# Attention inside a small vision tower: score groups of two units instead of three, ring places waited for one unit at a time

### What does this kernel compute?

```python
h = tok(x)                                             # (8, 3138, 128)
q, k, v = heads(layernorm(h) @ Wqkv.T + bqkv)          # 8 heads of 16
q, k = rope(q), rope(k)
attn = softmax(einsum('bhqd,bhkd->bhqk', q, k) * HEAD_DIM ** -0.5)
out = einsum('bhqk,bhkd->bhqd', attn, v)
h = h + merge(out) @ Wproj.T + bproj
# one expert chosen for each image from the mean of its normalised tokens
scores = softmax(mean(layernorm(h), axis=1) @ Wg + bg)
h = h + gate * (layernorm(h) @ We[idx] + be[idx])
```

### What does the change do?

The group has a size of its own, `GU = 2` units, where it was the number of slots. A head has 39 groups of two units. The three slots and the ring of six stay, and so do the unit's size and the order of the matmuls inside a unit or a strip. The scores still run three units ahead, so group i issues units 2i + 3 and 2i + 4, and then `pv` for the strips that units up to 2i + 1 complete. The places of the background pieces are translated from the old groups to the new by `group_of`, and the piece of the following image stands before the last unit of its group, as it did. ScalarE now waits before every unit for the strips that reach into the ring place it is about to write, where it waited at every third unit for three places together.

```diff
-GPH = UPH // SLOTS
+GU = 2
+GPH = UPH // GU
...
-GROUP_STRIPS = [range(strips_done(SLOTS * UW * i + UW) if i else 0, strips_done(SLOTS * UW * (i + 1) + UW))
-                for i in range(GPH)]
+GROUP_STRIPS = [range(strips_done(GU * UW * i), strips_done(GU * UW * (i + 1))) for i in range(GPH)]
...
+def group_of(slot):
+    return slot * 3 // 2 if slot < 13 else SECOND + 1 + (slot - 14) * 3 // 2
...
-                at.setdefault(head, {})[group] = i, part
+                at.setdefault(head, {})[group_of(group)] = i, part
                 group += 1
-        assert group <= (SECOND if group - 1 < SECOND else GPH)
+        assert group <= (13 if group - 1 < 13 else 26) and group_of(12) < SECOND and group_of(25) < GPH
...
                 act.wait_ge(scores, UPH * g + u + 2)
-                if u % SLOTS == 2:
-
-                    i = u // SLOTS - 1
-                    done = strips_begun(SLOTS * UW * i) if i >= 0 else strips_begun(SLOTS * UW * (GPH - 1)) - STRIPS
-                    act.wait_ge(used, STRIPS * g + done + 2 * STRIPS)
+
+                done = strips_begun(UW * (u - RING + 1)) if u >= RING else strips_begun(UW * (UPH + u - RING + 1)) - STRIPS
+                act.wait_ge(used, STRIPS * g + done + 2 * STRIPS)
...
-                        for n in range(SLOTS):
-                            if n == SLOTS - 1 and i in a_at:
+                        for u in range(GU * i + SLOTS, GU * i + SLOTS + GU):
+                            if u == GU * i + SLOTS + GU - 1 and i in a_at:
                                 background(i)
-                            if i < GPH - 1:
-                                qk(b, h, SLOTS * i + SLOTS + n)
+                            if u < UPH:
+                                qk(b, h, u)
                             elif h < HEADS - 1:
-                                qk(b, h + 1, n)
+                                qk(b, h + 1, u - UPH)
                             elif b < B - 1:
-                                qk(following(b), 0, n)
+                                qk(following(b), 0, u - UPH)
```

More of the change, by code:

```diff
@@ L71, in strips_begun @@
     return min(STRIPS, -(-columns // HALF))
-GROUP_STRIPS = [range(strips_done(SLOTS * UW * i + UW) if i else 0, strips_done(SLOTS * UW * (i + 1) + UW))
-                for i in range(GPH)]
+GROUP_STRIPS = [range(strips_done(GU * UW * i), strips_done(GU * UW * (i + 1))) for i in range(GPH)]
 SECOND = next(i for i in range(GPH) if NT in GROUP_STRIPS[i])
-assert GROUP_STRIPS[SECOND][0] == NT and GROUP_STRIPS[-1][-1] == STRIPS - 1
+assert UPH % GU == 0 and GROUP_STRIPS[-1][-1] == STRIPS - 1
 A_KINDS = ["embed", "rows", "value", "query", "key"]
```

### What did one profiled run look like?

The page is one execution under the profiler, slowest core; times in us unless marked ns, Lnnn a source line. Parts: engine busy times, 40 slices in busy tenths (PEclk is TensorE's granted clock), DMA queues, the critical chain, the costliest instruction groups (busy, mean ns, idle before and its releaser), DMA issues.

```text
span 4787.8 us, 109219 instructions
## 1 busy us (share of the span) xinstructions
PE 4544.3 (95%) x44762; PEld 2279.8 (48%) x44762; DVE 1204.9 (25%) x2773; ACT 4543.1 (95%) x5018; POOL 58.7 (1%) x76
## 2 busy tenths in 40 slices
PE   4799999999999999999999999999999999999994
PEld 3444444554445545454444544455444554444442
DVE  6203101243013420135011440124301243001304
ACT  0799999999999999999999999999999999999992
POOL 0000000000000000000000000000000000000000
PEclk9999999999999999999999999999999999999996
DMA  4324323533334432442334432353333442243122
GB/s 143 69 64 95 63 36 71 106 86 55 65 63 109 90 51 50 92 109 61 66 58 104 95 63 49 71 106 85 56 65 62 110 90 46 50 71 73 31 37 66
DMA packets 133878, 351.07 MB, mean 73 GB/s; under 512 B 22157, under 2 KB 94496, under 8 KB 119584
## 3 DMA queue, kind: packets, MB, share of 16 engines
q1 hardware_dynamic: 133328, 343.66, 35.3%
HBM read 224.79 MB, written 118.78 MB: 72 GB/s over the span
## 4 chain that ended last, share of the span: by engine, by line
ACT 44%; PE 43%; issue 9%; DVE 2%; DMA 1%; SPq 0%; DVEq 0%
ACT E L653 44%; PE PO L1139 21%; PE S L1116 18%; PE PO L1063 2%; PE PO L1040 1%; PE PO L1033 1%; PE PO L1030 1%; DMA XNT<-rows_scratch 0%; DMA QA<-shift_scratch 0%; DVE QB L771 0%; DVE QSH L778 0%; DVE PARTS L786 0%; DVE QSH L780 0%; DVE QB L781 0%; DVE QB L779 0%
## 5 line engine op out<-in xcount | busy, mean ns | idle before, releaser
L653 ACT ACTIVATE E<-S 128x1008 f32<-128x1008 f32 x4992 | 4536.6, 1063 | 141.1 <-PE S L1116 136.0
L1139 PE MATMUL PO<-E,VX 128*32 128x393 f32 (+4 forms) x27136 | 2462.4, 480 | 0.0
L1116 PE MATMUL S<-QA,KA 50*128 50x504 f32 (+30 forms) x13120 | 2116.5, 396 | 105.8 <-ACT E L653 42.6
L1116 PEld LDWEIGHTS S<-QA,KA 50*128 50x128 f32 x13120 | 1215.6, 182 | 1334.6 <-ACT E L653 1182.2
L1139 PEld LDWEIGHTS PO<-E,VX 128*32 128x32 f32 x27136 | 825.2, 109 | 928.7 <-issue 439.7
L906 DVE COPY OB<-PO 128x393 f32<-128x393 f32 x128 | 72.7, 568 | 1082.0 <-PE PO L1139 1077.5
L1040 PE MATMUL PO<-XNT,WQK 51*128 51x224 f32 x448 | 133.3, 387 | 30.8 <-DVE QB L771 30.5
L757 DVE TENSOR_TENSOR VRES<-PO,BV 128x512 f32<-128x512 f32 (+1 forms) x56 | 35.4, 634 | 471.7 <-PE PO L1033 471.7
L735 DVE COPY H<-PO 128x512 f32<-128x512 f32 (+1 forms) x56 | 35.5, 634 | 460.2 <-PE PO L1030 459.7
L899 DVE SCALAR_TENSOR_TENSOR VRES<-PO,gcol,VRES 128x512 f32<-128x512 f32 (+1 forms) x56 | 38.6, 693 | 447.0 <-PE PO L1063 446.7
L771 DVE TENSOR_SCALAR QB<-PO,BQK 128x448 f32<-128x448 f32 (+1 forms) x112 | 76.6, 684 | 266.6 <-PE PO L1040 262.6
(11 more groups left out here) (97 smaller groups left out, 862.0 us busy)
## 6 DMA issues: line engine op xcount, KB each, us to landing
QA<-qk_scratch SPq DMA_DIRECT2D x384, 196.1 KB
KA<-qk_scratch SPq DMA_DIRECT2D x384, 196.1 KB
qk_scratch<-PARTS SPq DMA_DIRECT2D x96, 448.0 KB, 3.0
o_scratch<-OB SPq DMA_DIRECT2D x128, 196.5 KB, 2.0
v_scratch<-VRES SPq DMA_DIRECT2D x32, 400.0 KB, 2.4
VH<-v_scratch SPq DMA_DIRECT2D x64, 200.0 KB, 2.8
DX<-r_scratch SPq DMA_DIRECT2D x48, 196.5 KB
XN<-o_scratch SPq DMA_DIRECT2D x48, 196.5 KB
```

The lines of the kernel that those rows point to most:

```text
L653: nc.scalar.activation(E[:, at:at + UW].rearrange("p (n w) -> p n w", w=BW), S[u % SLOTS][:, :, 0:BW], ACT.Exp, scale=SCALE).then_inc(prob ...
L1116: last = nc.tensor.matmul(S[u % SLOTS][0:r, n, at:at + w], KA[par][rows_, kt * P:kt * P + r].bitcast(F32R), QA[par][rows_, q0:q0 + w].bitc ...
L1139: last = nc.tensor.matmul(PO[half][32 * j:32 * j + 32, to:to + c1 - c0], VX[par][0:r, kt, :], E[0:r, c0 % EW:c0 % EW + c1 - c0], start=kt ...
```

### What were the times without the change?

| | before |
|---|---|
| time, median of 3 | 4791.28 us (4790.34 to 4793.45) |
| profiled execution | time 4789.7 us, span 4787.8 us |
| TensorE matmul busy | 4544.3 us, 95% |
| ScalarE busy | 4543.1 us, 95% |
| VectorE busy | 1204.9 us, 25% |
| GpSimd busy | 58.7 us, 1% |
| mean DMA rate | 73 GB/s |
| chain that ended last | ACT 44%, PE 43%, issue 9%, DVE 2% |

### Faster or slower?

The edit cost 0.59% of the run time.

| | before | after |
|---|---|---|
| time, median | 4791.02 us (4790.34 to 4793.45) | 4819.1 us (4818.17 to 4821.66) |
| ratio | 1 | 1.0059 (95% interval 1.0044 to 1.0074) |
| span of the profiled execution | 4787.8 us | 4818.0 us |
| TensorE matmul busy | 4544.3 us | 4625.2 us |
| ScalarE busy | 4543.1 us | 4555.0 us |

The change made the kernel slower by 28 us, 0.59%. With the same number of matmuls TensorE is busy 81 us longer, and the chain that ended last now runs through TensorE for two thirds of the span.

What follows compares the result with a forecast made beforehand. The prediction took ScalarE's exponentials to bound the attention loop, with TensorE close behind. Added switches, 9 to 27 us at worst, against part of 10 us won back gave -8 to +20 us, likeliest +3: 4794 us, range 4774 to 4824.

Steps and rivals of the forecast that it cites:

- ScalarE bounds the loop and TensorE follows closely: Attention loop: ScalarE's 4992 exponentials busy 4536.6 us, 0.909 us each; TensorE busy 68.92 to 70.57 of a head's 71 us.
- 10 us to be won: Attention loop: of 141.1 us idle before exponentials, 131.0 are one wait before the first, so about 10 us remain.
- 832 more alternations: TensorE in the attention loop: 39 switches between scores and values a head in place of 26, over 64 heads.
- The price of an alternation: TensorE, scores to values and back: 0.05 to 0.1 us for a pair of switches, 0.7 to 1.3 us a head.
- perhaps 30 heads: Heads with background work, TensorE slack 0.43 us: 0.3 to 0.9 us stick out of each, 9 to 27 us at worst.
- The gains: Attention loop: looser scores deadline, smaller ring waits and more time for the last background piece win back some of 10 us.
- no change: Whole kernel: time within 0.2% of before, chance 0.40, against 0.25 for faster and 0.35 for slower.
- The sum behind it: Whole kernel: costs and savings together give -8 us to +20 us, likeliest +3 us.
- The strongest way to the slower side: All heads: TensorE becomes the bound, 832 x 0.07 us is 58 us, less slack in lighter heads, about 4825 us.

### Why was the prediction right about the mechanism and wrong about the likeliest outcome?

The main cause: groups of two make 39 alternations between scores and values in a head instead of 26, and each costs TensorE about 0.20 us, 2.6 us for a head. In most heads that fits into TensorE's slack: of some 166 us of additional TensorE work in all 64 heads (832 x 0.20, an estimate) at most 28 us became device time. In the fourth and fifth head of an image, which hold 14 query or key pieces and 8 projection pieces, it lifts TensorE's work, together with 1.2 us by which these pieces became dearer, from about 68.5 us to 72.3, over the 69.6 us that ScalarE needs at its pace. They had taken 71.5 us, as the pieces stand close together and hold TensorE up there even where the head's sum has slack, and then took 73.5. Fourteen such heads make 26.6 us: they grew by 1.8 to 2.1 us each, in the first image, which has no projection pieces there, by 1.3 and 1.1. With the query and key pieces of just these heads cut to 16 columns, and the rest of the change in place, the kernel took 4793.5 us instead of 4819.1, and the distance to the kernel before with the same short pieces was 6 us instead of 28. Another 4.2 us lie in the very first head, told below, and all other heads together are 1.2 us shorter.

- That ScalarE bounds the loop and TensorE follows closely: right as a start. But the prediction took 0.909 us for an exponential, its busy time by the count, as the floor, and so allowed 10 us to be won. The exponentials start 0.892 us apart where nothing holds them, and before the change 95 us were already lost against that pace. Small gaps hide where the records of neighbours overlap.
- That 832 more alternations in the whole kernel would be the cost, paid only where background work leaves TensorE no slack: right, and this is what happened.
- The price of an alternation, estimated at 0.05 to 0.1 us: too low by a factor of two or more. This is the step that failed. The fixed 0.13 us of a values block was read rightly (0.14 by the blocks of both traces), but it was marked down because the scores block ahead of it took only 1.18 us from start to start. That block says nothing of the fixed cost, as it had itself been held back by ScalarE; free of waits three units take 1.02 us, two take 0.70, and the scores side adds 0.06.
- Which heads pay, and how much: "perhaps 30 heads" at 0.3 to 0.9 us. It was 12 heads at 1.8 to 2.1 us and two at 1.3 and 1.1. The number 30 rested on no row. Heads with 24 or 21 short pieces (embedding, values) grew by less than 0.4 us; what a head's pieces cost together decides, and not how many they are. Pieces also cost more in smaller groups, which was left out: a query piece 0.34 us instead of 0.29, a projection piece 0.22 instead of 0.16, 22 times in such a head.
- The gains, 8 us at best from looser deadlines and finer ring waits: all heads but those fourteen and the very first were together only 1.2 us shorter. The finer waits on the kernel before changed nothing (4790.7 us against 4791.4).
- The forecast of 4794 us and "no change" as the likeliest case was therefore wrong. The sum behind it ended at +20 us, or 4811; 4819.1 us lies within the stated range of 4774 to 4824 only because that was drawn wider than the sum, which is luck. The strongest way to the slower side, TensorE as the bound in all heads at 4825 us, came near the time by another way: the price was higher than assumed, and the heads that paid were few. With its own figures it could not have come about: 13 x 0.07 = 0.9 us a head is less than the 2.08 us of slack in a head without background work.

A tempting account that fell: after the change 69 us of the exponentials' lateness had a ring place as the last thing awaited, before it 4 us. With seven ring places that wait was gone, and the kernel still took 4814.7 us, 26.5 us more than the kernel with groups of three and seven places. In the trace of that kernel the same heads were as long, and the exponentials waited for scores instead.

The account of TensorE's alternations goes further in the same direction: groups of one unit, 50 blocks of values in a head, took 4964.4 us, and the chain that ended last ran through TensorE for 94% of the span. The price per block was higher there than 0.2 us, about 0.26, as scores blocks of one unit are dearer and pieces stood alone in groups without a strip; 4885 us had been expected.

The first head of the first image, 4.2 us longer, was in no step of the prediction. Until 152.1 us before and 161.0 us after the change TensorE's blocks took nearly twice their later time (two strips 2.7 us from start to start against 1.46), and there the traces' records of the full clock, 2.4 GHz, begin. With seven ring places they begin at 155.5 us in groups of two and 152.0 us in groups of three, and the head is 1.9 us longer instead of 4.2. All four kernels with groups of two or one came to the full clock at 155.5 us or later, all four with groups of three by 152.7 us. Why smaller groups come to it later stays open.

### What carries over to other kernels?

Where one engine alternates between two shapes of matmul, price the alternation from blocks that wait for nothing, of two different lengths, and set the engine's whole work, stage by stage, against the other engine's pace from start to start: a mean slack of some per cent hides the two stages out of eight in which it is used up. What stands in a stage is to be counted by what it costs, and not by the number of its pieces. A wait that comes last by the profile is not yet the cause: if the same engine is late for everything, taking that wait away only shows the next one.

### What did the runs show of the hardware?

- TensorE needed a fixed 0.14 us for a values block of one or two strips, beside 0.66 us a strip, and about 0.06 us for a scores block of two or three units, beside 0.32 to 0.34 us a unit; between the two kinds of block the tile changes from 50 rows by 128 columns to 128 rows by 32 columns.
- Exponentials of 128 x 1008 elements last 1055 ns in the median (before) and yet start 892 ns apart when none waits. The Trainium skill, ScalarE: Activation LUTs, section What ACT_TABLE_LOAD costs, gives 186 ns + 0.833 ns an element for an activation with immediate operands, and an overlap of 93 ns between neighbours. That would be 1026 ns each, estimated from the page, and 933 ns apart; the traces show 892 ns, and the measurement decides.
- After TensorE's wait of 26 us for the first head's data, blocks of one strip took 1.46 us until the record of the full clock (2.4 GHz) began, at 161.0 us, and 0.80 us later. Ahead of that record the trace holds none, and the views' 1.00 is no measurement there. Before the change the record began at 152.1 us.
